# Two transformer blocks on one core: stages listed tile by tile, first and last tile's head products shared between two engines, and the first MLP's activation in one step

**Profile.** The page is one execution under the profiler, slowest core; times in us unless marked ns, Lnnn a source line. Parts: engine busy times, 40 slices in busy tenths (PEclk is TensorE's granted clock), DMA queues, the critical chain, the costliest instruction groups (busy, mean ns, idle before and its releaser), DMA issues.

```text
span 196.9 us, 5670 instructions
## 1 busy us (share of the span) xinstructions
PE 170.1 (86%) x2230; PEld 126.4 (64%) x2230; DVE 138.8 (70%) x382; ACT 85.4 (43%) x195; POOL 121.3 (62%) x215
## 2 busy tenths in 40 slices
PE   7997975988978888999999999999678889669974
PEld 2363363974863775789689688968548746347652
DVE  6432227146878998898998999889897986766411
ACT  3134154155355355655757565574525413432010
POOL 4310101113969969977995995899499499776100
PEclk9999699699999999999999999999999999966999
DMA  6941554999993000000000000000000000000000
GB/s 173 244 183 26 135 139 141 240 267 224 230 232 64 3 0 3 3 2 3 15 3 0 18 3 0 5 20 0 5 15 0 3 0 15 5 15 0 0 15 18
DMA packets 8477, 12.16 MB, mean 62 GB/s; under 512 B 1538, under 2 KB 7170, under 8 KB 8450
## 3 DMA queue, kind: packets, MB, share of 16 engines
q1 hardware_dynamic: 8196, 11.73, 24.2%
q10 hardware_dynamic: 254, 0.07, 0.1%
HBM read 10.98 MB, written 0.81 MB: 60 GB/s over the span
## 4 chain that ended last, share of the span: by engine, by line
PE 59%; POOL 18%; DVE 13%; issue 5%; ACT 4%; POOLq 0%; DVEq 0%
POOL pa L246 10%; PE bank_f L992 7%; PE bank_b L992 7%; PE bank_a L920 6%; POOL pq L238 5%; PE bank_f L1009 4%; PE bank_e L1018 3%; DVE s L673 3%; PE bank_f L1030 3%; PE bank_e L1009 3%; PE bank_e L992 2%; POOL rstd L367 2%; PE bank_a L854 2%; PE bank_f L848 2%; PE bank_s L904 2%
## 5 line engine op out<-in xcount | busy, mean ns | idle before, releaser
L246 POOL TENSOR_TENSOR pa<-P,QKV 128x288 f32<-128x288 f32 x64 | 48.9, 792 | 1.5 <-ACT P L503 1.5
L238 POOL TENSOR_TENSOR pq<-QKV 128x288 f32<-128x288 f32 x64 | 46.3, 763 | 1.0 <-ACT QKV L499 1.0
L365 POOL TENSOR_TENSOR ve<-mv,epst 128x1 f32<-128x1 f32 x32 | 6.5, 202 | 60.1 <-DVE mv L604 60.1
L697 DVE TENSOR_REDUCE bank_d<-pa 128x36 f32<-128x576 f32 x32 | 24.0, 749 | 5.0 <-POOL pa L246 5.0
L673 DVE TENSOR_REDUCE s<-pq 128x64 f32<-128x576 f32 x32 | 22.7, 741 | 2.4 <-POOL pq L238 2.3
L367 POOL TENSOR_TENSOR rstd<-ve,mhalf 128x1 f32<-128x1 f32 x32 | 17.9, 560 | 2.5
L613 DVE SCALAR_TENSOR_TENSOR bank_d<-X,mv,MOD 128x144 f32<-128x144 f32 x32 | 12.1, 394 | 7.0 <-ACT MOD L437 5.8
L992 PE MATMUL bank_f<-xmT,w1m 128*128 128x128 f32 x64 | 13.6, 297 | 1.1 <-ACT xmT L445 1.1
L992 PE MATMUL bank_b<-xmT,w1m 128*128 128x128 f32 x64 | 13.8, 300 | 0.7 <-ACT xmT L445 0.5
L1009 PE MATMUL bank_f<-w,hT 128*128 128x144 f32 (+1 forms) x80 | 11.8, 295 | 2.4 <-DVE X L635 2.4
L622 DVE SCALAR_TENSOR_TENSOR xm<-bank_d,rstd,MOD 128x144 f32<-128x144 f32 x32 | 10.2, 344 | 4.7 <-POOL rstd L367 3.8
(11 more groups left out here) (134 smaller groups left out, 388.4 us busy)
## 6 DMA issues: line engine op xcount, KB each, us to landing
MOD<-kept SPq DMA_DIRECT2D x16, 216.0 KB, 5.8
MOD<-kept SPq DMA_DIRECT2D x16, 108.0 KB, 3.6
MOD<-kept SPq DMA_DIRECT2D x24, 54.0 KB, 3.3
wa<-in_wa SPq DMA_DIRECT2D x4, 270.0 KB, 5.1
w<-in_dn SPq DMA_DIRECT2D x2, 360.0 KB, 6.5
w1m<-in_up SPq DMA_DIRECT2D x2, 288.0 KB, 5.5
out<-X SPq DMA_DIRECT2D x8, 72.0 KB, 1.6
X<-in_x SPq DMA_DIRECT2D x1, 432.0 KB, 6.3
```

The lines of the kernel that those rows point to most:

```text
L238: return engine.tensor_tensor(pq[:, hs], q.unsqueeze(2).broadcast_to([P, n, H, HD]), k.unsqueeze(1).broadcast_to([P, n, H, HD]), ALU.mult)
L246: return engine.tensor_tensor(pa[:, hs], p.unsqueeze(2).broadcast_to([P, n, HD, H]), v.unsqueeze(1).broadcast_to([P, n, HD, H]), ALU.mult)
L697: nc.vector.tensor_reduce(o1[:, hs], pa[:, hs], axis=AX.X, op=ALU.add).then_inc(S["dve_o1"], 1)
```

**Old kernel.**

| what | value |
| --- | --- |
| time, median of 3 runs | 196.97 us (196.58 to 199.09) |
| the profiled execution: its own time, its span | 198.72 us, 196.9 us |
| TensorE matmul busy | 170.1 us (86%), 2230 matmuls |
| VectorE busy | 138.8 us (70%) |
| GpSimd busy | 121.3 us (62%) |
| ScalarE busy | 85.4 us (43%) |
| chain that ended last | PE 59%, POOL 18%, DVE 13%, issue 5%, ACT 4% |

**Computes.**

```python
mod = silu(c) @ Wa + ba                               # shift, scale, gate, twice per block
x = x + g_msa[:, None, :] * _attn(_modulate(_ln(x), sh_msa, sc_msa), Wq, Wk, Wv, Wp, bp)
x = x + g_mlp[:, None, :] * _mlp(_modulate(_ln(x), sh_mlp, sc_mlp), W1, b1, W2, b2)
# block 0: scores over positions, mask, softmax;  _mlp = silu(x @ W1 + b1) @ W2 + b2
# block 1, attention over the heads of each position:
attn = jnp.einsum('nthd,ntkd->nthk', q * scale, k)
attn = jax.nn.softmax(attn, axis=-1)
out = jnp.einsum('nthk,ntkd->nthd', attn, v)
# block 1: _mlp = gelu(x @ fc1_w + fc1_b) @ fc2_w + fc2_b
```

**Patch.** The turns are gone. Each of GpSimd, ScalarE, VectorE and TensorE has a written list of stages with tile numbers, so the order may differ from tile to tile; waits that the order makes needless are left out, and some waits stand in the lists. VectorE makes two of the four pieces (of four heads each) of `pq` and of `pa` for tiles 0 and 7, and for tiles 1 to 6 one piece of `pa` and none of `pq`; GpSimd makes the rest. Adding epsilon to the variance moves from GpSimd to VectorE. The first MLP's activation was a tanh on ScalarE and a combination on VectorE, with the weights `w2` halved beforehand; it is now ScalarE's Silu, straight from PSUM into `hT`. The last tile gets other PSUM banks for three stages of block 1. The useless products are placed anew: 8 + 3 + 9 before and in the filling (before: 8 + 14) and 45 at the end (before: 40). The lists are cut here.

```diff
 SCALE_A = 1
-MAX_LAG = 7
 GROUPS = (0, 1, 2, 4)
 DIRECT = 2
-POOL_PIECES = 8
 HP = 2
 WARMUP = 8
-POOL_SCORES, POOL_VALUES = (1, 0, 2, 3), (2, 3, 1, 0)
-SCORES, VALUES = (0, 1, 2, 3), (2, 3, 1, 0)
+LAST = TILES - 1
 
 
...
+        def third_norm_bank(t):
+            return bank_a if t == LAST else bank_f
+
+        def up1_banks(t):
+            return bank_b if t == LAST else bank_f, bank_s[:, LAST - t] if t >= LAST - 1 else bank_e
+
+        def project1_bank(t):
+            return bank_c if t == LAST else bank_f
...
             def inverse_root(t, i):
 
-                pool.wait_ge(S[f"var{i}"], t + 1)
-                nc.gpsimd.tensor_tensor(ve[i][:], mv[i][:, 1:2], epst[:], ALU.add).then_inc(S[f"pool_ve{i}"], 1)
-                pool.wait_ge(S[f"pool_ve{i}"], t + 1)
+                pool.wait_ge(S[f"ve{i}"], t + 1)
                 nc.gpsimd.tensor_tensor(rstd[i][:], ve[i][:], mhalf[:], ALU.pow).then_inc(S[f"rstd{i}"], 1)
 
             def score_products(t, piece):
-                if not first(t):
-                    pool.wait_ge(S["dve_s1"], (t - 1) * HG + SCORES.index(piece) + 1)
                 pool.wait_ge(S["act_qkv"], t + 1)
                 for h in range(piece * HG, (piece + 1) * HG, HP):
-                    head_scores(nc.gpsimd, t, slice(h, h + HP)).then_inc(S["pool_pq"], 1)
+                    last = head_scores(nc.gpsimd, t, slice(h, h + HP))
+                last.then_inc(S[f"pq{piece}"], 1)
 
             def value_products(t, piece):
-                if not first(t):
-                    pool.wait_ge(S["dve_o1"], (t - 1) * HG + VALUES.index(piece) + 1)
                 pool.wait_ge(S["act_p1"], t + 1)
                 for h in range(piece * HG, (piece + 1) * HG, HP):
-                    head_values(nc.gpsimd, t, slice(h, h + HP)).then_inc(S["pool_pa"], 1)
-
-            def turn(i, have):
-
-                if have(4):
-                    t = i - 4
-                    score_products(t, 0)
-                    score_products(t, 2)
-                    score_products(t, 3)
-                if have(0):
-                    t = i
-                    inverse_root(t, 0)
-                if i == 0:
-                    rest_of_setup()
-                if have(5):
-                    t = i - 5
-                    inverse_root(t, 3)
-                if have(4):
-                    t = i - 4
-                    value_products(t, 2)
-                if have(3):
-                    t = i - 3
-                    inverse_root(t, 2)
-                if have(4):
-                    t = i - 4
-                    value_products(t, 3)
-                    value_products(t, 1)
-                if have(2):
-                    t = i - 2
-                    inverse_root(t, 1)
-                if have(4):
-                    t = i - 4
-                    value_products(t, 0)
-                if have(3):
-                    t = i - 3
-                    score_products(t, 1)
-
-            pipeline(pool, turn)
+                    last = head_values(nc.gpsimd, t, slice(h, h + HP))
+                last.then_inc(S[f"pa{piece}"], 1)
+
+            inverse_root(0, 0)
+            rest_of_setup()
+            inverse_root(1, 0)
+            inverse_root(2, 0)
+            inverse_root(0, 1)
+            inverse_root(3, 0)
+            inverse_root(0, 2)
+            inverse_root(1, 1)
+            score_products(0, 1)
+            score_products(0, 0)
+            inverse_root(4, 0)
+            inverse_root(1, 2)
+            value_products(0, 2)
+            inverse_root(2, 1)
+            inverse_root(5, 0)
+            value_products(0, 3)
...
+            inverse_root(7, 2)
+            value_products(6, 3)
+            value_products(6, 1)
+            inverse_root(5, 3)
+            score_products(7, 0)
+            score_products(7, 1)
+            value_products(7, 3)
+            value_products(7, 2)
+            inverse_root(6, 3)
+            inverse_root(7, 3)
...
-            def tanh_hidden(t):
+            def silu_hidden(t):
                 act.wait_ge(S["pe_up0"], t + 1)
-                nc.scalar.activation(th[:, 0:MC - 1, :].rearrange("p m t -> p (m t)"), bank_b[:], ACT.Tanh, scale=0.5)
-                nc.scalar.activation(th[0:ML, MC - 1, :], bank_c[0:ML, 0:P], ACT.Tanh, scale=0.5).then_inc(S["act_th"], 1)
+                nc.scalar.activation(hT[0][:, 0:MC - 1, :].rearrange("p m t -> p (m t)"), bank_b[:], ACT.Silu)
+                nc.scalar.activation(hT[0][0:ML, MC - 1, :], bank_c[0:ML, 0:P], ACT.Silu).then_inc(S["act_h0"], 1)
 
...
+            copy_direct(1)
+            copy_norm(0, 0)
+            spread_keys(0)
+            copy_queries(0)
...
+            exp_causal(4)
+            silu_hidden(3)
+            gelu_hidden(0)
+            copy_probs(4)
+            spread_values(5)
...
+            gelu_hidden(4)
+            silu_hidden(7)
+            exp_heads(6)
+            copy_norm(7, 2)
+            copy_qkv(7)
+            copy_norm(5, 3)
+            gelu_hidden(5)
+            exp_heads(7)
+            copy_norm(6, 3)
+            gelu_hidden(6)
+            copy_norm(7, 3)
+            gelu_hidden(7)
...
-            def halve_w2():
-
-                dve.wait_ge(load["dn0"], 16)
-                nc.vector.tensor_scalar_mul(w2[0][:, 0:MC - 1, :], w2[0][:, 0:MC - 1, :], 0.5)
-                nc.vector.tensor_scalar_mul(w2[0][0:ML, MC - 1, :], w2[0][0:ML, MC - 1, :], 0.5).then_inc(S["w2half"], 1)
...
+            def variance_eps(t, i):
+                dve.wait_ge(S[f"var{i}"], t + 1)
+                nc.vector.tensor_scalar_add(ve[i][:], mv[i][:, 1:2], EPS).then_inc(S[f"ve{i}"], 1)
...
-            def silu_hidden(t):
-
-                freed(dve, "pe_dn0", t)
-                dve.wait_ge(S["act_th"], t + 1)
-                nc.vector.scalar_tensor_tensor(hT[0][:, 0:MC - 1, :].rearrange("p m t -> p (m t)"),
-                                               th[:, 0:MC - 1, :].rearrange("p m t -> p (m t)"), 1.0, bank_b[:],
-                                               ALU.add, ALU.mult)
-                nc.vector.scalar_tensor_tensor(hT[0][0:ML, MC - 1, :], th[0:ML, MC - 1, :], 1.0, bank_c[0:ML, 0:P],
-                                               ALU.add, ALU.mult).then_inc(S["dve_h"], 1)
+            def score_products(t, piece):
+                dve.wait_ge(S["act_qkv"], t + 1)
+                head_scores(nc.vector, t, slice(piece * HG, (piece + 1) * HG)).then_inc(S[f"pq{piece}"], 1)
+
+            def value_products(t, piece):
+                dve.wait_ge(S["act_p1"], t + 1)
+                head_values(nc.vector, t, slice(piece * HG, (piece + 1) * HG)).then_inc(S[f"pa{piece}"], 1)
 
             def sum_scores(t, piece):
...
+            score_products(0, 3)
+            sum_scores(0, 1)
+            score_products(0, 2)
+            sum_scores(0, 0)
+            dve.wait_ge(S["pe_xT0"], 4)
+            modulate(4, 0)
+            sum_scores(0, 3)
...
+            modulate(5, 3)
+            score_products(7, 2)
+            score_products(7, 3)
+            sum_scores(7, 2)
+            sum_scores(7, 3)
+            sum_scores(7, 0)
+            sum_scores(7, 1)
...
+            heads_context(6, 1)
+            heads_shift(7)
+            heads_to_rows(6)
+            features_to_rows(6)
+            value_products(7, 1)
+            value_products(7, 0)
+            sum_values(7, 1)
+            gate(6, 2)
+            heads_sum(7)
+            residual(6, 2)
+            sum_values(7, 3)
...
             direct(0)
-            keep_at_work(bank_e[:], 6)
+            keep_at_work(bank_e[:], 3)
...
-                if i == 0:
-                    freed(pe, "act_q", t)
-                    freed(pe, "act_k", t)
-                if i == 3:
-                    freed(pe, "dve_x3", t)
...
-                if i == 0:
-                    freed(pe, "act_h1", t - 2)
-                if i == 1:
-                    freed(pe, "dve_x2", t + 2)
-                pe.wait_ge(S[("dve_h", "act_h1")[i]], t + 1)
+                pe.wait_ge(S[("act_h0", "act_h1")[i]], t + 1)
...
-            def turn(i, have):
-
-                if have(2):
-                    t = i - 2
-                    weigh_values(t)
-                if have(6):
-                    t = i - 6
-                    mlp_out(t, 1)
...
+            direct(1)
+            transpose_norm(0, 0)
+            keep_at_work(bank_b[:], 2)
+            queries_keys(0)
+            values(0)
+            modulation(0)
+            pe.wait_ge(S["act_q"], 1)
+            transpose_norm(1, 0)
+            causal_scores(0)
+            queries_keys(1)
+            keep_at_work(bank_c[:], 2)
+            transpose_probs(0)
+            values(1)
+            weigh_values(0)
+            keep_at_work(bank_b[:], 3)
+            transpose_context(0)
+            keep_at_work(bank_c[:], 2)
+            project0(0)
...
+            pe.wait_ge(S["act_h1"], 5)
+            project1(5)
+            mlp_out(7, 0)
```

(243 more changed lines are left out.)

737 lines of the change are left out of this document (466 added, 271 removed), and 4 rows, old and new, of the table S.

**Forecast.** The prediction took TensorE to bound the kernel in the middle, with gains left in filling and draining. Its terms summed to 9.5 us, less half a microsecond for table loads: 197.0 - 9.0 = 188.0 us, range 182 to 195.

**Outcome.** Run time went down by 5.4%.

The changed kernel takes 186.83 us (median of 4 runs, 185.49 to 187.82) against 196.83 us (with a fourth run of before in the median): a ratio of 0.9463, with a 95% interval of 0.9362 to 0.9565. That is faster by 10 us. The profiled execution took 185.49 us, with a span of 183.7 us; the one of before took 198.72 us, so the two spans differ by more (13.2 us) than the medians do.

A forecast was written before the change was run, and what follows sets the result against it.

The forecast's parts named there:

- The middle can give almost nothing: From 80 to 100 us TensorE is busy 19.74 us of 20 and its useful products stay, so almost no gain there.
- Sharing the last tile's products: In the draining, GpSimd sheds 3.1 and 3.2 us of products; VectorE takes them plus sums, so 4.5 of 6.3 us kept.
- Sharing the first tile's products: In the filling, the first tile's score products are split between GpSimd and VectorE the same way: 2 us kept.
- the middle's pieces: In the middle, a value piece and epsilon use up the room the combination leaves on VectorE: about 0.
- The combination that leaves VectorE: 685 ns leave VectorE and the path per tile: about 1 us at the two ends; half a microsecond returned for table loads.
- The free order in filling and draining: Lists without stages waiting behind others while filling and draining: 2 us, the least sure term.
- The strongest way to the other side: Six to eight more table loads put 8 to 10 us on ScalarE, TensorE starves mid-kernel: 201 us; slower by over 2%: 0.08.

**Why the prediction was right in its total and wrong in its terms.**

The forecast was 188 us, in the range 182 to 195, with 78% on faster by over 2%. Measured were 186.83 us, so direction, size and range hold. The sum behind it doesn't: its terms erred in both directions and cancelled out.

**The main cause.** What made the kernel faster is work moved from GpSimd to VectorE, and Silu in place of two steps, under a new order of stages. VectorE takes 14 of the 64 pieces (of four heads each) of the head products from GpSimd: with all of them back on GpSimd the kernel took 193.0 us in place of 186.8, 6.2 us more, the largest share. The Silu takes 0.96 us per tile from VectorE and from the path: with tanh and combination put back it took 192.2 us, 5.4 us more, but 3.8 us of that lie around a hole in TensorE's work that no wait in the profile explains; where the products were all on GpSimd, the Silu gave 2.0 us (195.0 to 193.0). With neither relief the new order took 195.0 us, about 2 us less than before (196.8). VectorE's own work didn't shrink: it rose from 138.8 to 144.2 us, while GpSimd's fell from 121.3 to 102.7.

**"The middle can give almost nothing, since TensorE is busy 19.74 us of 20."** This is the step that failed first. Measured between the starts of the first MLP's activation of tile 2 and of tile 7, the middle took 87.0 us before and 84.2 us after, 2.8 us less; with all products back on GpSimd it took 86.7 again, so the sharing makes 2.5 us of it. The stretch from 80 to 100 us didn't stand for the whole middle. Before, its neighbours were (columns: start:end, length, then PE, PEld, DVE, ACT, POOL busy us, granted clock, DMA share, GB/s):

```profile
60.00:80.00 20.00, 16.68 (x277) 11.93 (x278) 18.19 (x52) 9.45 (x27) 17.89 (x30) 1.00 0.04 8
...
120.00:140.00 20.00, 18.23 (x308) 15.13 (x301) 17.93 (x48) 13.01 (x27) 15.10 (x24) 1.00 0.02 7
```

From tile 2 to tile 7 TensorE was idle for 6.7 us of 87.0 before, for 6.8 of 86.7 with all products on GpSimd, and for 5.3 of 84.2 changed. And a relief of every tile also shortens the filling and the draining, where TensorE isn't full.

**Sharing the last tile's products, put at 4.5 us.** Mis-sized: with the last tile alone put back on GpSimd the kernel took 187.1 us, 0.2 us more, with overlapping intervals, and the last stretch of its profile was 1.6 us longer. Two things were left out. VectorE was busy 9.99 us of 10 from 150 to 160 us in the changed kernel, with sums as well as products. And the two engines slow each other down on these products: at the same time, GpSimd needs 4.07 us for four pieces of two heads, alone 6.04 us for eight, and its longest single one took 1367 ns against 802 ns at most before. The page "SBUF — State Buffer" of the Trainium skill, section "SBUF: two separate sides", says that VectorE and GpSimd share one pair of ports: when a VectorE instruction reads two inputs from SBUF and GpSimd reads SBUF too, whichever starts first has the pair for its whole instruction, and the other is blocked. The trace agrees in kind: these VectorE products read two SBUF tensors, and both engines' durations grow while both run. In size it shows less than a full block: GpSimd's four pieces took 1.05 us more than half of the eight, where VectorE's two products would take 1.4 us at their shortest (two of 0.71 us).

**Sharing the first tile's products, put at 2 us, and the middle's pieces at nothing.** Too little: all sharing together is worth 6.2 us, of which 0.2 to 1.6 belong to the last tile, so 4.6 to 6.0 us to tiles 0 to 6. How it divides between the first tile and the others wasn't measured.

**The combination that leaves VectorE, put at 1 us, less half for table loads.** Mis-sized: with tanh and combination put back the kernel took 192.2 us, 5.4 us more. How much of that is the combination's own isn't settled. Of the difference in the profiles 1.3 us are in the middle and at the end and 1.5 us ahead of tile 1's activation. The other 3.8 us lie between tile 1's and tile 2's, where TensorE stood idle for 2.5 us with no wait that the profile shows, and then had some 3 us at the lower clock; the changed kernel has 0.7 us of such a hole there. With all products on GpSimd the Silu gave 2.0 us, so 2 to 3 us is the estimate. Where the combination stood in VectorE's list was my choice, so a better place might cost less.

**The free order in filling and draining, put at 2 us.** As a term it was near: with neither relief the new order gave about 2 us (195.0 against 196.8). With the first stages alone put back in their old order the kernel took 188.4 us, 1.6 us more; the new first stages alone, put into the kernel before, gave 2.6 us. But the terms can't simply be added: on top of the order, Silu alone gave 2.0 us and sharing alone 2.8, and both together 8.1.

**The strongest way to the other side: table loads, 201 us.** The loads did rise from 14 to 24, more than the six to eight assumed, and ScalarE's busy time from 85.4 to 98.5 us. It stayed nearly harmless since the lists mostly put Exp ahead of the Silu, so that the Silu's load runs while TensorE makes the product. The danger was real: in the turns, with Silu and a second wait ahead of it, each turn had 1.28 us of load between TensorE's product and the Silu, a turn took 18.3 us in place of 17.2, and the kernel 206.2 us. The page "ScalarE: Activation LUTs" of the Trainium skill, section "What ACT_TABLE_LOAD costs", gives about 1283 ns for a load, and the trace agrees to the nanosecond; it adds about 1380 ns of drain for every switch, and there the traces differ: a load began 0.01 us after the Silu had ended, and Exp started 0.02 us after the load.

**What stays open.** First, the hole in TensorE's work in the filling, and why it is longer in some of these kernels. Second, whether the new order is needed for the two reliefs to pay. All of the change but the order took 205.1 us, but with exposed loads in it; Silu alone in the same turns, with the same exposed loads, took 206.2 us. So there the sharing and the epsilon made 1.1 us, with overlapping intervals, where the sharing made 6.2 under the lists. Silu alone was 8.9 us slower than before (197.25 us in the same series); without this some 196 us would be left for all but the order (an estimate from these two runs). That speaks for an order that is needed, and doesn't show it.

**What to carry to other kernels.**

- Undo each part of a many-part change, and all of them but one: here the order alone gave about 2 us, either relief on top of it 2 to 3, and both together 8. An engine that is 99% busy in one stretch doesn't mean that the others' work is free of cost: TensorE was idle for 6.7 us over the whole middle.
- Look where in the execution an undone part shows: of the 5.4 us that the Silu seemed to be worth, 3.8 lay at one place, around a hole that the changed part doesn't explain.
- Before work is split between VectorE and GpSimd, price the pieces while both run, not alone: here a piece on GpSimd cost up to 1.7 times as much (1367 ns against 792), and one on VectorE up to 1.9 times (1341 against 710).
- When an activation of another table is put in, look where its load lands: in these kernels it hid in the wait with work ahead of it and a single wait, and lay on the path behind a second wait.

**What the runs showed of the hardware.**

TensorE's clock falls after an idle stretch also in the middle of work. In the changed kernel TensorE was idle for 2.8 us, to 37.5 us, waiting for the second block's modulation vectors; the granted clock of the stretch from 37 to 40 us was 0.50 (the 1.2 GHz level), and it cost part of the lead that the new order had won:

```profile
34.00:37.00 3.00, 0.76 (x7) 0.52 (x5) 0.38 (x1) 0.66 (x2) 0.27 (x1) 0.99 0.49 172
37.00:40.00 3.00, 2.46 (x8) 2.11 (x9) 1.10 (x4) 1.76 (x5) 0.00 (x0) 0.50 1.04 227
```

With tanh and combination put back it was idle for 2.5 us, to 60.3 us, and the granted clock from 62 to 64 us was 0.50 as well.

Silu and Gelu don't share a table: in the changed kernel a load stands between the two even where one follows the other (load at 92.66 us, 0.01 us behind the Silu), while Tanh ran without a load both after Exp and after Gelu. And in these kernels a table load is taken ahead of a wait when the activation has one wait (load at 32.82 us, Silu at 36.16, tile 0 of the kernel before with Silu), and stands behind it when it has two (load at 105.86 us, Silu at 107.15, tile 4): the same code but for one `wait_ge` that was already true.
